# A graph-attention and expert kernel: another order for the layer norm, the transposes and the first half-projection

### Which function is being tuned?

```python
# x: 384 tokens x 1024; weights 1024 x 1024, float32
h = layernorm(x)                                   # no gain, no bias
q = h @ wq.T + bq;  k = h @ wk.T + bk;  v = h @ wv.T + bv
q2 = q @ wiq.T + biq;  k2 = k @ wik.T + bik;  v2 = v @ wiv.T + biv   # 16 heads of 64
mask = -inf everywhere, softplus(edge weight) at 6144 edges (src, dst), a value on the diagonal
attn = softmax(q2 @ k2.T / 8 + mask)
x = x + (attn @ v2) @ wo.T + bo
# feed-forward part: layer norm, a router that picks 2 of 8 experts for a token,
# each expert: layer norm, W1 and W2 (1024 x 512), x1 * silu(x2), Wo (512 x 1024)
x = x + ffn(layernorm(x))
```

### What does the change do?

Twenty matmuls of the identity are put ahead of the first transpose, four ahead of the second and third tile's transposes and four behind the last; they write a bank (B[3]) whose content is not used. The layer norm of tiles 0 and 1 moves from VectorE to ScalarE, as one activation with a scale and a bias, for which GpSimd computes -mean * rstd in two more small operations. VectorE takes the statistics of all three tiles first and normalises only tile 2. GpSimd fills the base of the mask ahead of the layer norm's values instead of behind them (its three diagonal fills stay behind). VectorE forms the lo part of the first three transposed pieces ahead of the first weight chunk's. The first chunk's matmuls are ordered by term, all hi-hi of four banks first, then hi-lo, then lo-hi, each term with a wait of its own. The banks of the half-projections are given out anew. The number of matmuls of the projections is the same.

```diff
@@ -279,6 +279,7 @@
         mv = small[:, 36:42].rearrange("p (t k) -> p t k", t=NT)
         rs = small[:, 42:48]
         halfneg = small[:, 48:49]
+        nmr = small[:, 50:52]
         negmax = small[:, 52:61].rearrange("p (b i) -> p b i", b=3)
         rsum = small[:, 61:70].rearrange("p (b i) -> p b i", b=3)
 
@@ -309,9 +310,9 @@
         SCORES, TURNED = B[3:6], [B[1], B[2], B[0]]
 
         def banks(group):
-            if group == 11:
-                return [B[6], B[7], B[0]]
-            return B[0:4] if group % 2 == 0 else B[4:8]
+            if group >= 10:
+                return [B[0], B[1], B[7]] if group == 10 else [B[6], B[2], B[0]]
+            return [B[3], B[7], B[0], B[1]] if group % 2 == 0 else [B[2], B[4], B[5], B[6]]
 
 
         X_HALVES = [(half, t) for half in range(2) for t in range(NT)]
@@ -435,13 +436,18 @@
                                pattern=[[1, WIN * P]], channel_multiplier=-1).then_inc(consts_ready, 1)
             pool.iota(dump[:, :].rearrange("p (g w) -> p g w", w=WIN), pattern=[[0, EG // WIN], [P, WIN]], base=N * N, channel_multiplier=1,
                       allow_small_or_imprecise_dtypes=True).then_inc(consts_ready, 1)
+            link(pool.memset(mask8[:, :, :], NEG))
             for t in range(NT):
 
                 pool.wait_ge(stats_ready, t + 1)
                 link(pool.tensor_scalar(rs[:, t:t + 1], mv[:, t, 1:2], EPS, None, ALU.add))
-                pool.tensor_tensor(rs[:, 3 + t:4 + t], rs[:, t:t + 1], halfneg, ALU.pow).then_inc(rstd_ready, 1)
-
-            link(pool.memset(mask8[:, :, :], NEG))
+                ins = pool.tensor_tensor(rs[:, 3 + t:4 + t], rs[:, t:t + 1], halfneg, ALU.pow)
+                if t < 2:
+                    link(ins)
+                    link(pool.tensor_tensor(nmr[:, t:t + 1], mv[:, t, 0:1], rs[:, 3 + t:4 + t], ALU.mult))
+                    ins = pool.tensor_scalar(nmr[:, t:t + 1], nmr[:, t:t + 1], -1.0, None, ALU.mult)
+                ins.then_inc(rstd_ready, 1)
+
             for t in range(NT):
                 pool.affine_select(out=mask8[:, t, t * P:(t + 1) * P], in_=mask8[:, t, t * P:(t + 1) * P], compare_op=ALU.not_equal,
                                    fill=0.0, base=0, pattern=[[-1, P]], channel_multiplier=1).then_inc(base_filled, 1)
@@ -575,6 +581,9 @@
                 ins.then_inc(act_chain, 1)
                 act.wait_ge(act_chain, chain[0])
 
+            for t in range(2):
+                act.wait_ge(rstd_ready, t + 1)
+                act.activation(xin[:, t, :], xin[:, t, :], ACT.Identity, scale=rs[:, 3 + t:4 + t], bias=nmr[:, t:t + 1]).then_inc(normed, 1)
             split_hi(0)
             for half, t in X_HALVES:
                 act.wait_ge(x_turned, 2 * t + half + 1)
@@ -755,6 +764,7 @@
 
             def x_norm(t):
                 dve.wait_ge(rstd_ready, t + 1)
+                dve.wait_ge(normed, t)
                 dve.tensor_scalar(xin[:, t, :], xin[:, t, :], mv[:, t, 0:1], rs[:, 3 + t:4 + t], ALU.subtract, ALU.mult).then_inc(normed, 1)
 
             def x_rest(n):
@@ -764,14 +774,13 @@
                 dve.tensor_tensor(xt_lo[cut], x_bank(t, half).rearrange("p (k n) -> p k n", k=CK),
                                   f32(xt_hi[cut]), ALU.subtract).then_inc(x_lo, 1)
 
-            x_stats(0)
-            x_stats(1)
-            x_norm(0)
-            x_stats(2)
-            x_norm(1)
+            for t in range(NT):
+                x_stats(t)
             x_norm(2)
+            for n in range(NT):
+                x_rest(n)
             split_lo(0)
-            for n in range(2 * NT):
+            for n in range(NT, 2 * NT):
                 x_rest(n)
             split_lo(1)
 
@@ -1156,13 +1165,16 @@
                     ins = pe.matmul(o, a[s], b[m], start=first and n == 0, stop=last and n == 2)
                 return ins
 
-            def keep_busy(times):
+            def keep_busy(times, bank=B[1]):
 
                 for _ in range(times):
-                    pe.matmul(B[1][:, 0:P], ident[:, :], ident[:, :], start=True, stop=True)
+                    pe.matmul(bank[:, 0:P], ident[:, :], ident[:, :], start=True, stop=True)
 
             pe.wait_ge(consts_ready, 2)
+            keep_busy(20, B[3])
             for t in range(NT):
+                if t:
+                    keep_busy(4, B[3])
                 pe.wait_ge(normed, t + 1)
                 for k in range(KT):
                     ins = pe.transpose(x_bank(t, k // CK)[:, (k % CK) * P:(k % CK + 1) * P], xin[:, t, k * P:(k + 1) * P], ident[:, :])
@@ -1231,7 +1243,28 @@
                                 (at_hi[:, h % 2, j, :], at_lo[:, h % 2, j, :]), j == 0, j == NT - 1)
                 ins.then_inc(o_ready, 1)
 
-            for i in range(11):
+            def first_half():
+
+                for n, (s, m) in enumerate(((0, 0), (0, 1), (1, 0))):
+                    if n == 0:
+                        pe.wait_ge(hi_done, 1)
+                        pe.wait_ge(x_hi, NT)
+                    elif n == 1:
+                        pe.wait_ge(x_lo, NT)
+                    else:
+                        wait_lo(pe, 0)
+                    for b in range(4):
+                        if n == 0 and b >= 2:
+                            pe.wait_ge(x_lo, b - 1)
+                        for k in range(CK):
+                            ins = pe.matmul(banks(0)[b][:, 0:N], weight(0, k, slice(b * P, (b + 1) * P))[s], (xt_hi, xt_lo)[m][:, k, :],
+                                            start=n == 0 and k == 0, stop=False)
+                ins.then_inc(chunk_used, 1)
+
+            keep_busy(4, B[3])
+            first_half()
+            half(0, (1,))
+            for i in range(1, 11):
                 half(i)
             scores(0)
             half(11, (0,))
```

### What does the profiler show before the change?

One profiled execution on the slowest core, in us unless ns is written; L12 is line 12 of the kernel. 1 busy time (PEld: TensorE's weight loads), 2 busy tenths in 40 slices (PEclk: granted clock), 3 DMA queues, 4 the chain that ended last, 5 costly groups with the idle time before them and its releaser, 6 DMA issues.

```text
span 537.0 us, 6836 instructions
## 1 busy us (share of the span) xinstructions
PE 496.9 (93%) x2583; PEld 439.1 (82%) x2583; DVE 399.3 (74%) x654; ACT 283.2 (53%) x406; POOL 189.5 (35%) x164
## 2 busy tenths in 40 slices
PE   3899999999999999999999999758999999999984
PEld 2899999999999987788888887646887877877772
DVE  5756989954444345589886875887898898898985
ACT  3443342423424225498886215436788688688630
POOL 5100443665564102288885822150020000000462
PEclk9999999999999999999999998759999999999988
DMA  8359566442334532302006362366869889888453
GB/s 303 134 213 385 120 264 239 158 158 89 147 94 150 194 105 78 131 1 79 1 1 234 125 237 99 136 241 233 320 249 422 342 340 414 344 304 361 162 191 119
DMA packets 21073, 106.33 MB, mean 198 GB/s; under 512 B 4864, under 2 KB 5248, under 8 KB 11312
## 3 DMA queue, kind: packets, MB, share of 16 engines
q1 hardware_dynamic: 15472, 91.53, 44.9%
q0 software_dynamic: 3696, 7.96, 4.5%
q10 hardware_dynamic: 1872, 6.39, 4.0%
HBM read 98.97 MB, written 6.91 MB: 197 GB/s over the span
## 4 chain that ended last, share of the span: by engine, by line
PE 56%; DVE 26%; ACT 9%; DMA 4%; issue 3%; POOL 1%; SPq 0%; ACTq 0%; DVEq 0%
PE ps L1156 51%; DVE lo L748 15%; ACT xg L665 3%; PE ps L1220 3%; ACT hi L569 3%; DMA raw<-in_wg 2%; DVE eqt L835 1%; ACT xg_hi L669 1%; DMA xg<-z_rows,slot_tok 1%; DVE x2sg L1069 1%; DMA z_rows<-xfb 1%; DVE small L753 1%; PE ps L1264 1%; ACT x2sg L674 1%; DVE ht_lo L1028 1%
## 5 line engine op out<-in xcount | busy, mean ns | idle before, releaser
L748 DVE TENSOR_TENSOR lo<-raw,hi 128x2048 fp32r<-128x2048 f32 x70 | 161.7, 2332 | 46.8 <-ACT hi L569 46.6
L569 ACT ACTIVATE hi<-raw 128x2048 fp32r<-128x2048 f32 x70 | 131.6, 1912 | 68.8 <-PE ps L1156 57.4
L454 POOL DMA_INDIRECT mask_rows<-colf,bits x48 | 61.8, 1287 | 93.7 <-DVE bits L843 44.2
L481 POOL TENSOR_SCALAR pr<-pr,small 128x384 f32<-128x384 f32 x48 | 59.1, 1249 | 53.5 <-DVE small L857 53.5
L1156 PE MATMUL ps<-xt_hi,hi 128*128 128x384 f32 x192 | 65.4, 341 | 2.2 <-DVE xt_lo L764 2.2
L1156 PE MATMUL ps<-xt_lo,hi 128*128 128x384 f32 x192 | 65.2, 339 | 0.0
L1156 PE MATMUL ps<-xt_hi,lo 128*128 128x384 f32 x192 | 65.1, 339 | 0.0
L1156 PE MATMUL ps<-hi,xg_hi 128*128 128x512 f32 x128 | 51.6, 403 | 5.7 <-DVE lo L748 3.9
L1156 PE MATMUL ps<-hi,xg_lo 128*128 128x512 f32 x128 | 50.9, 397 | 0.0
L1156 PE MATMUL ps<-lo,xg_hi 128*128 128x512 f32 x128 | 50.8, 397 | 0.0
L1156 PE MATMUL ps<-t_hi,hi 128*128 128x384 f32 x128 | 43.1, 337 | 0.6 <-DVE t_lo L794 0.6
(11 more groups left out here) (212 smaller groups left out, 1045.9 us busy)
## 6 DMA issues: line engine op xcount, KB each, us to landing
raw<-in_wf SPq DMA_DIRECT2D x42, 1024.0 KB, 7.0
raw<-in_wg SPq DMA_DIRECT2D x28, 1024.0 KB
xfb<-in_wf SPq DMA_DIRECT2D x6, 1024.0 KB, 7.4
src_i<-in_srcb ACTq DMA_DIRECT2D x4, 768.0 KB, 4.2
dst_i<-in_dstb ACTq DMA_DIRECT2D x4, 768.0 KB, 8.7
y_rows<-y SPq DMA_DIRECT2D x6, 512.0 KB, 3.0
xin<-in_x SPq DMA_DIRECT2D x3, 512.0 KB, 4.7
xres<-in_x SPq DMA_DIRECT2D x3, 512.0 KB, 4.1
```

The costliest lines, as they stand in the source:

```text
L454: pool.indirect_dma_start(out=mbuf[:, :], out_offset=bass.IndirectOffsetOnAxis(ap=bits[:, 1, g:g + 1], axis=0), in_=colf[:, 5, g:g + 1], i ...
L481: pool.tensor_scalar(pr[:, h % 3, i, :], pr[:, h % 3, i, :], rinv[:, h % 3, i:i + 1], None, ALU.mult).then_inc(normalised, 1)
L569: act.activation(hi[SLOT[c]][:, :], raws[RAW[c]], ACT.Copy).then_inc(hi_done, 1)
L748: dve.tensor_tensor(lo[SLOT[c]][:, :], raws[RAW[c]], f32(hi[SLOT[c]][:, :]), ALU.subtract).then_inc(lo_done, 1)
```

### How fast was the old version?

| what | value |
|---|---|
| median of 3 executions | 538.8 us |
| the three executions | 538.48, 543.7, 538.8 us |
| span of the profiled execution (its own device time is not given) | 537.0 us |
| TensorE busy | 496.9 us, 93% of the span, 2583 instructions |
| VectorE busy | 399.3 us, 74% |
| ScalarE busy | 283.2 us, 53% |
| GpSimd busy | 189.5 us, 35% |
| mean granted clock of TensorE | 0.970 |
| the chain of work that ended last, by engine | PE 56%, DVE 26%, ACT 9%, DMA 4% |

### What was predicted before the run?

TensorE was taken to bound the kernel from 17.1 us until well into attention. The first chunk's end moving from 27.0 to 23.9 us gave a 3.1 us gain (up to 4.5), hence 535.5 us, range 533.6 to 538.6.

### Faster or slower?

Run time went down by 1.2%.

Over 20 executions each, taken in turns on one chip, the kernel before took 538.97 us (median; 537.81 to 545.02) and the changed one 534.01 us (531.92 to 538.24). The ratio on record is 0.9881, with a 95% interval of 0.9855 to 0.9906: a gain of 6.4 us (0.0119 x 539), between 5.1 and 7.8. It is not the ratio of the two medians: they differ by 4.96 us, the least times by 5.9 us, so the gain is 5 to 6.4 us, depending on how the spread of the runs is weighed. Single runs far off (635 and more for the kernel before beside the experiments, 628 us in one experiment) are left out of all ratios. The profiled execution of the changed kernel has a span of 530.0 us, against 537.0 before.

What follows compares the result with a forecast made beforehand.

Steps and rivals of the forecast that it cites:

- TensorE bounds the kernel from its first projection matmul, and what is saved there reaches the end: From 17.1 us until attention is well under way, 1100 matmuls fill 199.39 of 201 us; time saved at the start reaches the end.
- the first matmuls at the slow pace cost 1.6 us before: First projection, kernel before: from 17.08 to 20.42 us some eleven matmuls take about 0.32 us instead of 0.18, costing 1.6 us.
- the term of the start: Before the first projection: three transpose sets and three of four idle calls, 1.1 us each, from 9.0 to 15.5 us.
- nothing else in the change should matter: Behind the start: no other part of the change affects the end; the mask is wanted only in attention and matmul counts stay.
- The strongest way to slower: At the start: TensorE stays slow through idle matmuls and transposes, first matmul about 23 us, time 543.5 us; slower by over 1%: 0.06.

### Why was the prediction wrong in size?

The prediction was 535.5 us, from a gain of 3.1 us at the start (538.8 - 3.1 is 535.7; 0.2 us of it is not accounted for). Measured were 534.0 us, and a gain of 6.4 us by the ratio of the runs (5.1 to 7.8), 5.0 us by the medians and 5.9 us by the least times. Its direction and its main path were right, and two steps failed.

**The main cause.** Of the 7.0 us between the two spans, 4.5 are at the start and 2.1 at the end of the program. The start is due to the order of terms: the first half-projection begins with its hi-hi matmuls as soon as the hi parts are there, and no longer waits for both lo parts. With that order, its banks and VectorE's new order of lo parts, but without idle matmuls, with the layer norm on VectorE and the mask filled later, the first chunk's matmuls were done 4.1 us earlier than before; with all of the change but the old order they were done only 0.2 us earlier. The 2.1 us at the end come of TensorE's last branch, which took 3.72 us before and 0.35 us after.

**Right: TensorE bounds the kernel from its first projection matmul, and what is saved there reaches the end.** It was busy for 199.1 of the 201 us from 44 to 245 us after the change too, and over twelve sets of timed runs, of eleven kernels, a microsecond at the start was worth 0.9 to 0.95 us of time.

**Right: the first matmuls at the slow pace cost 1.6 us before.** With the idle matmuls added to the kernel before and nothing else, its first chunk was done 1.84 us earlier, 0.2 us of it by the earlier start. But I treated pace and starting time as two independent terms, and they are not: the old order left TensorE waiting for 2.2 to 2.4 us ahead of its first matmul. In the changed kernel with the old order put back, the pace was slow again behind that wait (granted clock 0.53 from 16.9 to 20.3 us, the level of 1.2 GHz for most of it) in spite of all idle matmuls; in the kernel before with idle matmuls it held through 2.18 us. The new order closes the wait. In its presence idle matmuls are nearly worthless at the start: without them the first chunk was done 0.3 us later, and in all three traces of the new order without them the pace rose by itself, at 11.7 to 14.7 us. The Trainium skill, "TensorE: Matmul & The Clock Gate", in its closing table, warns of idle gaps between bursts of matmuls, as the clock falls back in them; here one of 2.42 us, shorter than those it warns of, was followed by the fall, and one of 2.18 us was not.

**Wrong, the term of the start: three sets of transposes and three of four idle calls, taken as 1.1 us each.** They took 0.88 us each (the first transposes start at 8.88 us, the first projection matmul at 14.16). I had divided the busy time of attention's transposes by their number, 19.5 us by 144. Those stand in rows of nine, and the busy time of each row, 1.2 us, holds the whole 0.27 us of the last one, while the next matmul already starts 0.96 us behind the row's start; within a row one follows the other after 0.11 us. That put the first matmul at 15.5 us instead of 14.16: 1.2 us by the price of the six sets, 0.1 us by their start at 9.0 instead of 8.88 us. It is 1.3 us of the missing 1.4 at the start (3.1 forecast, 4.5 measured).

**Wrong: nothing else in the change should matter.** The program's end, from the issue of its last store on, is 2.1 us shorter in the profile: 2.8 us instead of 4.9, with one load of 16 KB of instructions behind it instead of two. The idle matmuls bring this by their number, which shifts the code behind them. The kernel before with only idle matmuls added had the short end; the changed kernel without them, or with 20 calls more, had the long one. In the timed runs the long end costs 1.7 to 1.9 us. With both terms put right the sum is 4.5 x 0.95 + 1.8 = 6.1 us, against 6.4 by the ratio and 5.9 by the least times. The two prices are fitted to timed runs, those of these two kernels among them; without these they come out as 0.99 and 1.8, so the agreement is not only by construction.

The wait is in one instruction: behind its last wait TensorE takes a branch over code for crowded experts, which is not executed here, and this branch took 3.66 to 3.92 us in all eight traces with a long end and 0.35 or 0.36 us in the other twelve. The Trainium skill, "Runtime: NRT & Kernel Launch", section "Instruction fetch mechanics", says that instructions come in blocks of 16 KiB, or 256, and that a taken branch to a target outside the loaded ones must wait for a load. The traces agree: in the kernel before, a load of 16 KB starts 1.4 us into the branch, and the branch ends 1.4 us behind that load's 0.96 us.

Whether the target is loaded fits a count in the built programs, made after the runs. Ahead of the branch the kernel before has some 5300 TensorE instructions, each idle call four of them, and the branch jumps over some 360. Cut into blocks of 256, branch and target are two blocks apart in all eight programs with a slow branch, and one block apart in the twelve with a fast one. That holds for the 127 instructions put into the branch as well, which move the target and not the branch: they left the end long. This is an estimate with one free number: it needs 21 to 77 further instructions ahead of the kernel's own. No kernel was built to test it.

**The strongest way to slower** was an engine that stays slow through idle matmuls and transposes. It did not happen with 20 idle calls ahead: the pace rose at 7.1 us. A kernel with 4 calls ahead instead shows that it was real: the calls between the tiles went at the slow pace until 14.0 us and put the first matmul at 16.6 us.

**What the other parts gave.** The layer norm on ScalarE: 0.06 us at the start. The mask filled ahead: 0.03 us in the changed kernel, as the idle matmuls cover it. Both are below the 0.13 us between two traces of the changed kernel. The fill ahead does shorten tile 2's layer norm, from 1.1 us to 0.81. The changed kernel without idle matmuls and with VectorE's layer norm had the earliest first chunk of all (done 0.6 us ahead of the changed kernel), but a long end, and took 535.2 us in the median of its six runs, against a kernel before of 542.4 us (0.9875). No version was found that beats the changed kernel.

### What carries over to other kernels?

Where a product is a sum of terms whose operands are ready at different times, order the first tiles by term, across as many banks as there are, so that the engine starts on what is there and has no gap in which its clock can fall. Take a stream's price from its starts, one to the next in a row of the same length, and not from busy time over count. When a profile shows less gain inside the kernel than between the spans, look behind the last store: a branch there over unused code took 0.35 or 3.7 us here, depending on how many instructions stood ahead of it, and that was worth two microseconds.

### What did the runs show of the hardware that was not expected?

- **The end of the program depends on how many TensorE instructions stand ahead of its last branch.** With programs of 5680, 5887 or 5915 instructions the span ended 4.9 to 5.4 us after the last store's issue, with 5807 (or 256 more than that) it ended 2.5 to 2.9 us after, unless 40 increments of a semaphore stood there too (3.4 us), or the additional ones stood in a branch that was not entered (then 4.9 us). The branch itself took 0.35 or 0.36 us, or 3.66 to 3.92 us.
- **Transposes alone can bring TensorE to its fast pace.** With only transposes since 8.3 us, the third tile's eight took 1.58 us instead of 1.97; in another kernel the rise came at 11.7 us. The Trainium skill, "TensorE: Matmul & The Clock Gate", part 4, says that the fast clock does not engage in transpose mode, which the built programs give for these transposes; these two traces differ. In the kernel before, 5.9 us of transposes were followed by slow matmuls in both of its traces.
- **Small instructions are not small.** A one-column float32 matmul of the identity took 0.216 us in a row of 64, and an increment of a semaphore on TensorE 0.144 us in a row of 88.
- **A fill on GpSimd slows VectorE.** A layer norm of 128x1024 took 0.76 to 0.86 us alone, 1.11 beside GpSimd's fill in the changed kernel with the fill put behind, and 1.52 in the kernel before, where the fill of 1.06 us starts 0.1 us ahead of it.
- **The granted clock falls in stages that are not idle.** In one profile (the changed kernel with VectorE's layer norm) it was 0.88 from 222 to 250 us and 0.83 from 310 to 320, and the selection began 5.9 us later than in the changed kernel's profile, with the same start. Runs of one kernel differ by such falls: the changed kernel's 20 runs have mean clocks from 0.962 (538.2 us) to 0.977 (531.9 us).
